# Small VectorE instructions with one tensor operand, and a new order for the first image's norm, bases, weights and turned blocks

**Profiler page.** The page is one execution under the profiler, slowest core; times in us unless marked ns, Lnnn a source line. Parts: engine busy times, 40 slices in busy tenths (PEclk is TensorE's granted clock), DMA queues, the critical chain, the costliest instruction groups (busy, mean ns, idle before and its releaser), DMA issues.

```text
span 685.0 us, 16836 instructions; the slowest of 8 cores (680.4 to 685.0 us)
## 1 busy us (share of the span) xinstructions
PE 595.2 (87%) x7331; PEld 336.3 (49%) x7331; DVE 456.3 (67%) x692; ACT 365.5 (53%) x521; POOL 187.2 (27%) x134
## 2 busy tenths in 40 slices
PE   0444979999999999989967969999999999999993
PEld 0413764757544445444434864757454444444441
DVE  4789674627569999884668756346469999821333
ACT  0457452212328888767446834122327988776553
POOL 1542112332004554401120502323202765410000
PEclk9975999999999999999999989999999999999997
DMA  8800010004366632712616230000365542002333
GB/s 259 300 2 1 3 64 2 3 1 103 97 151 153 153 98 65 247 41 83 220 40 232 91 96 2 3 1 6 121 183 145 162 124 61 21 23 102 122 124 122
DMA packets 28411, 65.58 MB, mean 96 GB/s; under 512 B 5898, under 2 KB 14130, under 8 KB 26930
## 3 DMA queue, kind: packets, MB, share of 16 engines
q1 hardware_dynamic: 27760, 64.35, 31.8%
q10 hardware_dynamic: 578, 0.15, 0.1%
HBM read 35.82 MB, written 17.83 MB: 78 GB/s over the span
## 4 chain that ended last, share of the span: by engine, by line
PE 43%; DVE 37%; DMA 7%; issue 6%; ACT 5%; POOL 1%; SPq 0%; DVEq 0%; ACTq 0%
PE banks L1474 14%; DVE banks L1038 12%; PE banks L1299 8%; PE banks L1332 7%; DVE feat L970 4%; DVE feat L1066 4%; DVE bn_s L822 4%; PE banks L1339 3%; DMA pad<-x 3%; PE banks L1447 3%; DVE pad L999 3%; PE banks L1315 2%; DMA y<-feat 2%; DMA att<-pad 2%; DVE small L845 1%
## 5 line engine op out<-in xcount | busy, mean ns | idle before, releaser
L1474 PE MATMUL banks<-pix,w 128*128 128x512 f16 x768 | 169.9, 381 | 1.5 <-ACT work L660 1.0
L1447 PE MATMUL banks<-pad,diag 64*64 64x512 f16 x648 | 147.0, 380 | 1.6 <-DMA att<-pad 1.6
L1449 PE MATMUL banks<-att,diag 64*64 64x512 f16 x648 | 147.1, 380 | 0.0
L1451 PE MATMUL banks<-att,diag 64*64 64x512 f16 x648 | 147.1, 380 | 0.0
L1453 PE MATMUL banks<-pad,diag 64*64 64x512 f16 x648 | 147.0, 380 | 0.0
L1474 PEld LDWEIGHTS banks<-pix,w 128*128 128x128 f16 x768 | 74.8, 99 | 91.6 <-issue 3.0
L1447 PEld LDWEIGHTS banks<-pad,diag 64*64 64x64 f16 x648 | 67.2, 107 | 60.5 <-issue 7.5
L559 POOL TENSOR_TENSOR pix<-work,pix 128x1024 f16<-128x1024 f32 x32 | 68.3, 2135 | 89.1 <-ACT pix L668 89.1
L1038 DVE SCALAR_TENSOR_TENSOR banks<-feat,small,banks 128x1024 f32<-128x1024 f32 (+1 forms) x72 | 91.2, 1270 | 1.5
L678 ACT ACTIVATE att<-banks,c,i 128x512 f32<-128x512 f32 x64 | 49.3, 776 | 58.9 <-PE banks L1474 46.8
L1453 PEld LDWEIGHTS banks<-pad,diag 64*64 64x64 f16 x648 | 67.1, 107 | 6.0
(11 more groups left out here) (217 smaller groups left out, 1057.4 us busy)
## 6 DMA issues: line engine op xcount, KB each, us to landing
stage<-x SPq DMA_DIRECT2D x32, 512.0 KB, 5.8
y<-feat SPq DMA_DIRECT2D x64, 256.0 KB, 3.1
att<-pad SPq DMA_DIRECT2D x128, 82.5 KB, 2.4
pad<-x SPq DMA_DIRECT2D x3, 2048.0 KB, 12.4
stage<-x SPq DMA_DIRECT2D x2, 2048.0 KB, 10.6
stage<-x SPq DMA_DIRECT2D x2, 1024.0 KB, 8.3
att<-x SPq DMA_DIRECT2D x1, 2048.0 KB, 21.5
feat<-x SPq DMA_DIRECT2D x1, 2048.0 KB, 21.5
```

Source lines behind the costliest of these rows:

```text
L1447: mm(out[1][0:H], diag[0:H, t % 2, ws, i, 0, :], img16[0:H, xs, r + HR:r + ROWS, dx:dx + WW], start=first, stop=end)
L1449: mm(out[1][H:P], diag[0:H, t % 2, ws, i, 1, :], swap[0:H, k_sw, xs, dy:dy + HR, dx:dx + WW], start=first, stop=end)
L1451: mm(out[0][0:H], diag[H:P, t % 2, ws, i, 1, :], swap[H:P, k_sw, xs, dy:dy + HR, dx:dx + WW], start=first, stop=end)
L1474: ins = mm(pw_ps[n], w16[:, t, ws, u * P:(u + 1) * P], hid[:, j, t, hs, :], start=(t == 0 and ws + hs == 0), stop=(t == T - 1 and ws == 1))
```

**Old kernel.**

| what | before |
|---|---|
| median of 3 runs | 703.23 us (688.28 to 706.54) |
| profiled execution | 687.05 us |
| its span | 685.0 us (cores 680.4 to 685.0) |
| busy TensorE / VectorE / ScalarE / GpSimd | 87% / 67% / 53% / 27% |
| chain that ended last | TensorE 43%, VectorE 37%, DMA 7%, issue 6%, ScalarE 5% |
| first statistics instruction of the first image | 7.03 us |
| first softmax instruction (L873) of the first image | 91.73 us |

**Computes.**

```python
def _gn(v, G=32, eps=1e-5):                       # mean and variance of 16 channels x 4096 pixels
    ...
    return ((g - m) / jnp.sqrt(s + eps)).reshape(v.shape)

f = feats.reshape(B, C, H * W)
b = _l2norm(bases, axis=1)                        # 512 channels x 64 bases
for _ in range(3):
    attention = softmax(einsum('bcn,bck->bnk', f, b), axis=2)
    b = _l2norm(einsum('bcn,bnk->bck', f, _l1norm(attention, axis=1)), axis=1)
recon = einsum('bck,bnk->bcn', b, attention)

x = x + _L0_conv_ref(_gn(x), L0_conv_bases)
x = x + _L1_conv_ref(_gn(x), ...)                 # dw 3x3, bn, relu, prune, 1x1, bn, relu, prune
```

**Change tried.** Five small VectorE instructions that read two tensors (an SBUF column twice, or two columns) become a `tensor_scalar` whose second operand is a scalar pointer. In the first image's part, b0 is the normalised bases. The bases are normalised ahead of the second tile's statistics and kept in PSUM (`b0_f`), the six parameter products move behind the turned blocks, the split of the weights moves behind the fourth tile's norm; GpSimd takes 3072 in place of 1536 columns of the third tile's low half. Blocks change their owner in the first image (`EV_FIRST`), PE turns eight blocks ahead of the first logits, and 8, 12 and 12 warming multiplications replace 12, 16 and 15.

```diff
-WARM_LOW = 16
-WARM_BASES = 12
+WARM_LOW = 12
+WARM_BASES = 8
-WARM_NORM = 15
+WARM_NORM = 12
-    LOP0 = (3 * N // 4, 3 * N // 4, LOP, LOP)
+    LOP0 = (3 * N // 4, 3 * N // 4, 3 * N // 4, LOP)
     EV_VECTOR = (0, 1, 3, 5, 8, 9, 12, 13, 15, 16, 18, 20, 23, 25, 27, 29, 31)
+    EV_FIRST = (0, 1, 2, 3, 4, 7, 9, 12, 14, 16, 18, 20, 23, 25, 27, 29, 31)
...
+        b0_f = banks[:, 5, 256:256 + T * K].rearrange("p (t k) -> p t k", k=K)
...
             pow_a(0, 0)
+            pool.wait_ge(setup_v, SETUP_SQ + 1)
+            pool.tensor_tensor(b0_norm, b0_norm, half_c[0:K], ALU.pow).then_inc(setup_p, 1)
             pool.wait_ge(setup_v, 3)
...
             pow_a(0, 2)
-            pool.wait_ge(setup_v, 11)
-            pool.tensor_tensor(b0_norm, b0_norm, half_c[0:K], ALU.pow).then_inc(setup_p, 1)
...
-                if t == 2:
-                    for e in early[:FIRST_A]:
-                        take_block(0, e)
-            for e in early[FIRST_A:]:
-                take_block(0, e)
+            for e in range(EARLY):
+                if EV_OWNER[0][e] == 'a':
+                    take_block(0, e)
...
-                dve.tensor_tensor(dev, mv[:, 0:1], gm[:, 0:1], ALU.subtract).then_inc(dif_ok, 1)
+                dve.tensor_scalar(dev, mv[:, 0:1], gm[:, 0:1], None, ALU.subtract).then_inc(dif_ok, 1)
-                dve.tensor_tensor(dev, dev, dev, ALU.mult).then_inc(a_dev, 1)
+                dve.tensor_scalar(dev, dev, dev, None, ALU.mult).then_inc(a_dev, 1)
-                dve.scalar_tensor_tensor(nb_a[t], gm[:, 0:1], -1.0, s_a[t], ALU.mult, ALU.mult).then_inc(a_nb, 1)
+                dve.tensor_scalar(nb_a[t], gm[:, 0:1], s_a[t], -1.0, ALU.mult, ALU.mult).then_inc(a_nb, 1)
-                dve.tensor_tensor(den, den, rt, ALU.add).then_inc(den_ok, 1)
+                dve.tensor_scalar(den, den, rt, None, ALU.add).then_inc(den_ok, 1)
...
+            def b0_part(t):
+                step(dve.scalar_tensor_tensor(b0_f[:, t, :], work[:, 0, t * K:(t + 1) * K],
+                                              BASE_SCALE, b0_ps, ALU.mult, ALU.mult))
+                step(dve.tensor_copy(b0_hl[:, t, 0, :], b0_f[:, t, :]))
+                step(dve.tensor_tensor(b0_hl[:, t, 1, :], b0_f[:, t, :], b0_hl[:, t, 0, :], ALU.subtract))
...
             stats_a(0, 0)
...
+            step(dve.tensor_tensor(work[:, 2, 0:T * K], work[:, 0, 0:T * K], work[:, 0, 0:T * K], ALU.mult))
             variance_a(0, 0)
             shift_a(0, 0)
+            step(dve.tensor_copy(b0_norm, b0_sq))
+            dve.wait_ge(setup_p, 2)
+            step(dve.tensor_scalar(b0_norm, b0_norm, EPS_NORM, None, ALU.add))
+            step(dve.reciprocal(b0_norm, b0_norm))
+            step(dve.tensor_scalar(work[0:K, 1, 0:K], ident[0:K, 0:K], b0_norm, None, ALU.mult))
+            b0_part(0)
             stats_a(0, 1)
             spread_a(0, 1)
             variance_a(0, 1)
+            low_a(0, 0)
+            shift_a(0, 1)
+            b0_part(1)
+            b0_part(2)
+            stats_a(0, 2)
+            b0_part(3)
+            spread_a(0, 2)
+            low_a(0, 1)
+            variance_a(0, 2)
+            shift_a(0, 2)
+            stats_a(0, 3)
+            spread_a(0, 3)
+            variance_a(0, 3)
+            take_block(0, 0)
+            shift_a(0, 3)
+            take_block(0, 1)
+            take_block(0, 2)
+            w16_low(0)
+            take_block(0, 3)
+            w16_low(1)
+            take_block(0, 4)
+            w16_low(2)
+            w16_low(3)
+            low_a(0, 2)
+            take_block(0, 7)
+            take_block(0, 9)
+            low_a(0, 3)
+            take_block(0, 12)
+            take_block(0, 14)
+            for e in (16, 18, 20):
+                take_block(0, e)
+            dve.wait_ge(setup_p, 3)
             step(dve.tensor_tensor(prm[:, G1, :], prm[:, G1, :], prm[:, V1, :], ALU.mult))
...
-            shift_a(0, 1)
-            low_a(0, 0)
-            stats_a(0, 2)
...
             stat_a(0, 2)
             spread_a(0, 2)
             keep_warm(WARM_LOW, 4)
+            stat_a(0, 3)
+            spread_a(0, 3)
             pe.wait_ge(a_lov, 2)
             pe.wait_ge(a_lop, 2)
-            stat_a(0, 3)
-            turn_block(0, 0)
-            spread_a(0, 3)
...
-            for e in range(3, EARLY):
-                turn_block(0, e)
-                if e == 5:
-                    pe.wait_ge(setup_v, SETUP_W)
-                    keep_warm(WARM_BASES, 0)
-                    pe.wait_ge(setup_v, SETUP_B0)
-                if e >= 8:
-                    logits(b0_hl, (e - 8) % NG, [(e - 8) // NG])
+            for e in range(EARLY // 2):
+                if e == 1:
+                    pe.wait_ge(setup_v, SETUP_B0)
+                turn_block(0, e)
+            keep_warm(WARM_BASES, 0)
+            pe.wait_ge(setup_v, SETUP_W)
+            for i in range(EARLY // 2):
+                logits(b0_hl, i % NG, [i // NG])
+                turn_block(0, EARLY // 2 + i)
```

More of the change, by code:

```diff
@@ L107, in conv_preact_block @@
     EV_VECTOR = (0, 1, 3, 5, 8, 9, 12, 13, 15, 16, 18, 20, 23, 25, 27, 29, 31)
-    EV_OWNER = ['v' if e in EV_VECTOR else 'a' for e in range(NT)]
-    EV_DVE = EV_OWNER.count('v')
-    EV_NTH = [EV_OWNER[:e + 1].count(EV_OWNER[e]) for e in range(NT)]
+    EV_FIRST = (0, 1, 2, 3, 4, 7, 9, 12, 14, 16, 18, 20, 23, 25, 27, 29, 31)
+    EV_OWNER = [['v' if e in ev else 'a' for e in range(NT)] for ev in (EV_FIRST,) + (EV_VECTOR,) * (B - 1)]
+    EV_DVE = len(EV_VECTOR)
+    EV_NTH = [[own[:e + 1].count(own[e]) for e in range(NT)] for own in EV_OWNER]
     assert C == 512 and K == 64 and CH == 2 * MM and T == 4
@@ L276, in conv_preact_block @@
         PRM0 = 64
-        b0_ps, b0_sq = banks[:, 7, 128:128 + K], banks[0:K, 7, 120:121]
-        prm_ps = banks[:, 7, PRM0:PRM0 + 10 * T].rearrange("p (i t) -> p i t", t=T)
+        b0_ps, b0_sq = banks[:, 5, 128:128 + K], banks[0:K, 5, 120:121]
+        prm_ps = banks[:, 5, PRM0:PRM0 + 10 * T].rearrange("p (i t) -> p i t", t=T)
         sd_ps = banks[:, 7, 2:3]
+        b0_f = banks[:, 5, 256:256 + T * K].rearrange("p (t k) -> p t k", k=K)
         prm_in = sem("prm_in", 1, 16)
@@ L393, in conv_preact_block @@
         y_out = [sem(f"y_out{u}", PARTS, 16) for u in range(T)]
[L396 to L400, removed]
+        SETUP_SQ = 4
+        SETUP_D = SETUP_SQ + 4
+        SETUP_B0 = SETUP_D + 3 * T
+        SETUP_W = SETUP_B0 + T
         def place_T(e):
@@ L768, in body @@
                             for e in (2 * j - 4, 2 * j - 3):
-                                if e >= 0 and EV_OWNER[e] == 'a':
+                                if e >= 0 and EV_OWNER[b + 1][e] == 'a':
                                     take_block(b + 1, e)
@@ L781, in body @@
                     for e in range(EARLY - 4, EARLY):
-                        if EV_OWNER[e] == 'a':
+                        if EV_OWNER[b + 1][e] == 'a':
                             take_block(b + 1, e)
@@ L790, in _ @@
                           bases.rearrange("o (t p) k -> p t (o k)", p=P)).then_inc(bas_in, 16)
-            early = [e for e in range(EARLY) if EV_OWNER[e] == 'a']
             for t in range(T):
@@ L799, in _ @@
                     for i in range(T):
-                        act.wait_ge(setup_t, 2 + i)
+                        act.wait_ge(setup_t, 4 + i)
                         act.activation(w16[:, i, 0, :], banks[:, i, :], ACT.Identity).then_inc(setup_a, 1)
-                if t == 2:
-                    for e in early[:FIRST_A]:
-                        take_block(0, e)
-            for e in early[FIRST_A:]:
-                take_block(0, e)
+            for e in range(EARLY):
+                if EV_OWNER[0][e] == 'a':
+                    take_block(0, e)
             for b in range(B):
@@ L1177, in _ @@
             dve.memset(mhalf_c, -0.5).then_inc(filled, 1)
+            def b0_part(t):
[3 more added lines that the diff above has]
+                step(dve.tensor_tensor(b0_hl[:, t, 1, :], b0_f[:, t, :], b0_hl[:, t, 0, :], ALU.subtract))
             stats_a(0, 0)
-            spread_a(0, 0)
-            variance_a(0, 0)
             dve.wait_ge(setup_t, 1)
@@ L1186, in _ @@
             step(dve.tensor_scalar(prm[:, V2, :], prm[:, V2, :], EPS_BN, None, ALU.add))
-            shift_a(0, 0)
+            spread_a(0, 0)
+            dve.wait_ge(bas_in, 16)
+            step(dve.tensor_tensor(work[:, 2, 0:T * K], work[:, 0, 0:T * K], work[:, 0, 0:T * K], ALU.mult))
+            assert n[0] == SETUP_SQ, n[0]
+            variance_a(0, 0)
+            shift_a(0, 0)
+            dve.wait_ge(setup_t, 2)
+            step(dve.tensor_copy(b0_norm, b0_sq))
[3 more added lines that the diff above has]
+            step(dve.tensor_scalar(work[0:K, 1, 0:K], ident[0:K, 0:K], b0_norm, None, ALU.mult))
+            assert n[0] == SETUP_D, n[0]
+            dve.wait_ge(setup_t, 3)
+            b0_part(0)
             stats_a(0, 1)
@@ L1190, in _ @@
             variance_a(0, 1)
```

(50 more changed lines are left out.)

**Predicted.** Up to the first softmax a serial chain of four tiles' norm bounds the kernel, not TensorE. Removed waits of 14.7 us plus 2 to 4, less givebacks, net about 15: 687 to 672 us; 675 set, range 665 to 690.

**Effect.** Faster: a run takes 2.8% less time than it did.

| what | before | after |
|---|---|---|
| median of 4 runs | 695.75 us (687.66 to 706.54) | 667.14 us (666.7 to 670.95) |
| after / before, 95% interval | | 0.9717 (0.9693 to 0.9741) |
| profiled execution, its span | 687.05, 685.0 us | 667.47, 665.3 us |

Two of the four runs of the kernel before were disturbed ones, above 700 us; the ratio is taken without them. It says 2.8% less time, 18 to 21 us of 688.

The account below looks back on a forecast made before the run.

Parts of the forecast that it names:

- the direction: Whole kernel: faster by over 2% at chance 0.60, within 2% at 0.35, slower at 0.05.
- The waits removed: Norm before the first softmax: one held 128x4 product and two held shifts no longer wait, 5.76 + 6.23 + 2.74 = 14.7 us less.
- The bases in gaps of the norm and the weights no longer ahead of the fourth shift: First image's norm: bases (about 3.3 us) fill gaps, split weights (2.7 us) leave the fourth shift's path; 2 to 4 us gained.
- the low half that now stands ahead of the second tile's shift: First image's norm: VectorE's low half of the first tile now precedes the second shift, giving back 1.2 us.
- The fourth scaling: End of first image's norm, ScalarE: begun at 63.11 us before, forecast at about 49 us after.
- 1.1 us for the products: Ahead of the first softmax: the moved parameter products return there and give back 1.1 us.
- 1 to 2 us for blocks turned at half clock: Before the first softmax: TensorE, less warmed, may turn blocks at half its clock, giving back 1 to 2 us.
- a wait for ScalarE that had no price: Blocks from the sixth on wait for ScalarE's fourth scaling and high half (7.5 us together); no separate cost given.
- The second image gains nothing from its shift: Second image's norm: the held shift is followed by a wide instruction that waits as well, so no gain.
- The way to the other side: GpSimd precedes VectorE's low halves (6 us each, twice), scalar-pointer form waits, blocks queue behind ScalarE at half clock: 695 us.

**Why the prediction came out: the direction and the waits right, the size 5 us short.**

**The main cause.** Beside GpSimd's low halves of the first three tiles (6.0, 6.0 and 3.1 us), one VectorE instruction with two SBUF tensors each was held to their end: a 128x4 product for 5.92 us and two 128x1 shifts for 6.39 and 2.90 us. The later of the two shifts ran from 60.17 to 63.07 us and ended with this instruction of GpSimd's:

```profile
59.96 3.10 POOL L501 TENSOR_TENSOR feat<-att,feat 128x1536 f16<-128x1536 f32 x1
```

The change gives the shift a one-tensor form and leaves nothing else with two tensors behind GpSimd's start there. Both halves are needed: with the old form in the new order the first softmax began at 92.4 us and the kernel took 684.7; with the new form in the old order at 92.2 us and 687.0; before at 92.15 us and about 688; with both at 76.08 us and 667.1. For the 16.1 us up to the first softmax, out of 20.0 in the whole span, these four kernels show the cause. (They are no clean square for the whole time: the denominator's form and the warming went with the new order.) "Order" stands for several edits. Moving only the products back cost 5.1 us up to the first softmax, moving only the second tile's shift ahead of the low half 6.2; what the others do alone (GpSimd's 3072 columns of the third tile, the owners of the blocks, the place of the bases and weights) no run shows.

**The waits removed, 14.7 us: right.** That a one-tensor instruction passes a GpSimd low half was read from one 0.15 us instruction in the second image. In the changed kernel all three shifts do so at 0.20 to 0.21 us, although their scalars come from SBUF through pointers. The Trainium skill (SBUF — State Buffer, Who interferes with whom) says that a VectorE instruction with at most one SBUF input, outside the 2-port modes, does not contend with GpSimd, and that one with two SBUF inputs contends with a GpSimd instruction that reads SBUF. By that rule the shift passes and the product does not; the traces agree (0.21 against 5.92 us).

**The bases in gaps of the norm and the weights no longer ahead of the fourth shift, 2 to 4 us more: not seen where it was expected.** Averaged over the cores, the end of the fourth tile's high half came 63.4 us after the first statistics before and 49.8 after: 13.6 less (14.1 if counted from the start of the span). The waits removed, less 1.2 us for the low half that now stands ahead of the second tile's shift, are 13.5 already, so this term gave at most 0.6 us there. The trace before shows why for the weights: only three of the four splits (2.0 of 2.7 us) stood ahead of the fourth shift, and they ran in its waits for TensorE. From the start of the fourth statistics to the shift it took 8.5 us before and 8.7 after. The fourth scaling was forecast at about 49 us and came at 50.44, on a core whose input came 1.2 us later.

**Given back behind it: 1.1 us for the products, right; 1 to 2 us for blocks turned at half clock, with a wait for ScalarE that had no price: this step failed.** The blocks did run at the low clock:

```profile
48.54 6.09 PE L1320 MATMUL banks<-ident,feat 128*128 128x128 f16 x56
...
59.04 0.61 PE L1320 MATMUL banks<-ident,feat 128*128 128x128 f16 x8 [1.23 <-ACT pix L698]
```

The first seven took 0.87 us each, at a granted clock of 0.50 from 48 to 54 us (1.2 GHz); the one at 59.04 us, at 1.00 (2.4 GHz), made way for the next work after 0.44. But eight blocks were turned by 55.4 us, and the ninth could begin only when ScalarE had done the fourth tile and emptied a bank, at 59.04, so no cost of the half clock is seen. From the end of the fourth high half to the first softmax it took 21.1 us before and 19.1 after, on all cores: 2 us gained where loss was forecast, although the moved products cost 1.2 us there (with them put back it took 18.0). With the old form in the new order it took 19.1 us too, so the gain belongs to the order. Parts of it can be named: VectorE's low half of the fourth tile took 4.53 us there before, beginning beside one of GpSimd's once more, and 2.81 after; and the split of the bases, 2.9 us of VectorE's time, stood ahead of its last two low halves before. Which part gave how much no run isolates.

So the sum up to the first softmax came out partly by luck. Its terms add up to 12.4 to 15.4 us, and 15 was taken from the upper end; measured were 15.6 us from the first statistics on (16.1 with an earlier input), with a term of 2 to 4 us all but missing up to the end of the fourth high half, and 3.1 us gained behind it (2 net of the products' 1.2).

**The denominator: left out of the sum.** The prediction counted three held instructions and did not look at the fourth that the change rewrites, in each round of attention. It had waited behind the first of GpSimd's diagonals (0.82 us; 0.21 after), on the way to TensorE's transposes. The four intervals between rounds are 2.7 us shorter in sum, but 0.6 of that is stalls of TensorE without a recorded wait that two cores show in the trace before, so about 2.1 is left. With the two-tensor form alone put back the four are 2.7 us longer again, the last one 29.84 in place of 29.24 us; with only the warming put back it is 29.64.

The 5 us by which 15 fell short of 20.0 are thus 1.1 up to the first softmax, 2.1 in the rounds, 0.6 of those stalls, and 1.2 spread over the two long stretches, which no run isolates and which lie within the scatter of the cores.

**The second image gains nothing from its shift: right.** A shift there had been held for 3.03 us, and in the changed kernel that wait is passed on to the scaling behind it. Before (core 0; GpSimd's 3.09 us low half began at 353.44 us):

```profile
353.50 3.03 DVE L845 SCALAR_TENSOR_TENSOR small<-small 128x1 f32<-128x1 f32 x1 [0.66 <-POOL small L507]
356.57 2.41 DVE L853 TENSOR_SCALAR stage<-stage,small 128x4096 f32<-128x4096 f32 x1
```

After (core 4; GpSimd's began at 337.99 us):

```profile
338.06 0.21 DVE L843 TENSOR_SCALAR small<-small 128x1 f32<-128x1 f32 x1 [0.66 <-POOL small L508]
338.31 4.92 DVE L851 TENSOR_SCALAR stage<-stage,small 128x4096 f32<-128x4096 f32 x1
```

The two together take 5.2 in place of 5.5 us. The Trainium skill (VectorE: DVE Perf Modes, Mode 2×_2P) has a float32 tensor_scalar in SBUF read one tensor through both ports; 4096 columns in 2.41 us, 1.7 columns per ns, beside the two-tensor form's 1024 in 1.22, 0.84 per ns, agree. That this one waits for GpSimd is shown by the 4.92 us.

**The range.** 672 us was the sum and 675 the number given, with room for runs above the profiled one; the runs fell at 666.7 to 670.95. The measured 667.14 lies near the lower end of 665 to 690. With the denominator counted the sum would have been 669 to 670.

**The way to the other side**, 695 us with GpSimd getting ahead of VectorE's low halves, did not come, and its first step was real: when it was brought about for one tile, it cost 6.2 us.

**What to carry to other kernels.**

When a VectorE instruction of a few columns takes microseconds in a timeline, look which GpSimd instruction ends with it. Giving it a one-tensor form helps only if the next two-tensor or wide one-tensor instruction on VectorE does not stand right behind it. Plan the order so that VectorE's wide ones start before GpSimd's, and put beside GpSimd's what was not held here: statistics (4.83 us for eight instructions), copies from PSUM (0.69 us) and one-column forms with scalar pointers (0.21 us). Count every instruction that a change rewrites, small ones in a loop too, and check whether its reader is waiting or still at filler work.

**What was not expected of the hardware.**

- One-column `tensor_scalar` with scalar pointers takes 0.21 us where the two-tensor form alone takes 0.16: 0.05 us more, and it was never held.
- The same operation is held or not by its width: 128x1 passes in 0.21 us, 128x4096 beside GpSimd takes 4.92 in place of 2.41 us.
- In the second image some cores show one stall of TensorE of 3.3 to 3.5 us for which the profile shows no wait ("issue"): cores 0, 2, 3 and 5 before (and 1.4 us on core 6), cores 0 and 5 after, at 337 to 406 us. Averaged over the cores that is 1.9 us before and 0.8 after. Of the difference 0.6 us lies in round 1 to 2 of the second image and 0.4 ahead of its first softmax. Why they come and go stays open. One of them, before:

```profile
405.87 0.93 PE L1299 MATMUL banks<-b_hl,stage 128*128 128x64 f16 x14 [3.52 <-issue]
```
